# New slots for the steps of the backward softmax pass, ahead of the casts that share their engines

### What is the reference?

```python
def _segment_softmax(e, dst, num_segments):
    m = jax.ops.segment_max(e, dst, num_segments=num_segments)
    ...
    ex = jnp.exp(e - m[dst])
    denom = jax.ops.segment_sum(ex, dst, num_segments=num_segments)
    return ex / denom[dst]
...
h = jnp.maximum(_layernorm(x, axis=-1), 0.0)
x = x + _L0_gnn_ref(h, L0_gnn_W, src, dst)          # out = segment_sum((h * W)[src], dst)
...
eh = edge_h @ W_fcr.T
alpha = _segment_softmax(eh, dst, N)
agg = segment_sum(alpha * (h[src] + eh), dst)
```

### What does the change do?

VectorE's and ScalarE's step operations now stand ahead of the slot's cast, not behind it. The multiply moves up (c = 3 to 2 for the first step of a turn) or behind the next scan (c = 5 to 6 for the second). The turns, three in a row in slots 4 and 6 before, are now one in each of six slots: step st in slots 4, 5, 6, step st + 1 in slots 1, 2, 3 of the next turn; their copies and stores are spread likewise. The loads of maxima and edges are issued in other slots. The sums and the tail of a tile batch move from slot 0 to slots 1 and 3. On GpSimd the gather for the list of repeated cells comes after 8 groups of the scatter (16 before) and its additions from group 16 on (27 before).

```diff
-        GET_AT, ADD_AT = 16, 27
+        GET_AT, ADD_AT = 8, 16
...
# VectorE, for t, for c
-                    conv_at(dve, cast, 1, 0, t, c)
-                    if c == 0 and t and t % 2 == 0:
-                        for k in (t - 2, t - 1):
-                            sums_out(0, k, has[:, k:k + 1])
-                    if c == 0 and tail_at(t) is not None:
-                        tail0(tail_at(t))
...
                     elif c == 2:
                         bwd_scan(st + 1)
-                    elif c == 3:
                         bwd_mul(st)
                     elif c == 4:
                         bwd_sub(st + 1)
-                    elif c == 5:
+                    elif c == 6:
+                        if st + 2 < STEPS:
+                            bwd_scan(st + 2)
                         bwd_mul(st + 1)
-                    elif c == 6 and st + 2 < STEPS:
-                        bwd_scan(st + 2)
+                    if c == 1 and t and t % 2 == 0:
+                        for k in (t - 2, t - 1):
+                            sums_out(0, k, has[:, k:k + 1])
+                    if c == 3 and tail_at(t) is not None:
+                        tail0(tail_at(t))
+                    conv_at(dve, cast, 1, 0, t, c)
# SyncE, one turn ahead: n = t + 1
-                        if c == 0 and 2 < st + 2 < STEPS:
-                            bwd_maxima(st + 2)
-                        if c == 2 and st + 2 < STEPS:
+                        if c == 0 and st >= 2:
+                            bwd_maxima(st + 1)
+                        if c == 4:
+                            if st >= 2:
+                                bwd_maxima(st + 2)
                             bwd_edges(st + 2)
-                        if c == 4 and st + 3 < STEPS:
+                        if c == 6:
                             bwd_edges(st + 3)
-                        if c == 5 and st + 3 < STEPS:
-                            bwd_maxima(st + 3)
+            bwd_maxima(STEPS - 1)
# ScalarE
+            def turned_out(st, j):
+                h = st % 2
+                if j == 0 and st >= 2:
+                    act.wait_ge(b_st[h], 32 * (st // 2))
+                act.wait_ge(b_full, st * NB + j + 1)
+                S.activation(exo[h][:, :, 4 * j:4 * j + 4, :],
+                             flip[(st * NB + j) % 2].rearrange("p (m a c) -> p a m c", m=4, a=2),
+                             ACT.Copy).then_inc(b_free, 1)
...
+            def turned_before(st, c):
+                if c == 0:
+                    turned_out(st - 2, 2)
+                    turned_store(st - 2)
+                if c == 1:
+                    turned_out(st - 1, 0)
+                    turned_out(st - 1, 1)
+                if c == 2:
+                    turned_out(st - 1, 2)
+                if c == 4:
+                    turned_store(st - 1)
...
-                    conv_at(act, copied, 0, 0, t, c)
...
                     if c == 1:
+                        if st:
+                            turned_out(st - 1, 0)
                         exps(st)
+                        if st:
+                            turned_out(st - 1, 1)
+                    elif st:
+                        turned_before(st, c)
+                    if c == 0:
                         maxima(st + 1)
                     if c == 4:
-                        turned_out(st)
+                        turned_out(st, 0)
+                        if st + 2 < STEPS:
+                            maxima(st + 2)
                     if c == 5:
                         exps(st + 1)
-                    if c == 5 and st + 2 < STEPS:
-                        maxima(st + 2)
                     if c == 6:
-                        turned_out(st + 1)
+                        turned_out(st, 1)
+                    conv_at(act, copied, 0, 0, t, c)
# TensorE; chunk(0, t, c, ...) stays last in each slot
+            def bwd_turn(st, j):
+                w = st * NB + j
+                if j == 0:
+                    pe.wait_ge(b_xe, st + 1)
+                if w >= 2:
+                    pe.wait_ge(b_free, w - 1)
+                for n in range(2):
...
+                    elif c in (1, 2, 3):
+                        if c == 1:
+                            bwd_features(st)
+                        if st:
+                            bwd_turn(st - 1, c - 1)
+                    elif c in (4, 5, 6):
+                        if c == 4:
+                            bwd_features(st + 1)
...
+                        bwd_turn(st, c - 4)
```

More of the change, by code:

```diff
@@ L1336, in exps, with turned_store @@
                 S.activation(b_pm[st % 3], b_pm[st % 3], ACT.Exp).then_inc(b_ex, 1)
-            def turned_out(st):
-                h, b = st % 2, STEPS - 1 - st
[L1340 to L1346, removed]
+            def turned_out(st, j):
[6 more added lines that the diff above has]
+                             ACT.Copy).then_inc(b_free, 1)
+            def turned_store(st):
+                h, b = st % 2, STEPS - 1 - st
                 act.wait_ge(b_free, (st + 1) * NB)
@@ L1373, in _ @@
                     if c == 1:
+                        if st:
+                            turned_out(st - 1, 0)
                         exps(st)
+                        if st:
[3 more added lines that the diff above has]
+                    if c == 0:
                         maxima(st + 1)
                     if c == 4:
-                        turned_out(st)
+                        turned_out(st, 0)
+                        if st + 2 < STEPS:
+                            maxima(st + 2)
                     if c == 5:
                         exps(st + 1)
-                    if c == 5 and st + 2 < STEPS:
-                        maxima(st + 2)
                     if c == 6:
-                        turned_out(st + 1)
+                        turned_out(st, 1)
+                    conv_at(act, copied, 0, 0, t, c)
+            for c in (0, 1, 2, 4):
+                turned_before(STEPS, c)
             root()
@@ L1561, in bwd_features @@
                 features(st % 2, b_ea[st % 2]).then_inc(b_mm, 1)
[L1563 to L1573, removed]
+            def bwd_turn(st, j):
[5 more added lines that the diff above has]
+                for n in range(2):
+                    cols = slice(2 * j + n, SB, BL)
+                    TP(flip[w % 2][:, n * 2 * P:n * 2 * P + P], b_pm[st % 3][:, cols], ident[:, :])
+                    mm = TP(flip[w % 2][:, n * 2 * P + P:(n + 1) * 2 * P], xe[:, cols], ident[:, :])
+                mm.then_inc(b_full, 1)
             def chunk(p, t, c, width, table):
@@ L1615, in _ @@
                             fwd(t * FWD_N + FWD_AT.index(c))
[L1616 to L1621, removed]
+                    elif c in (1, 2, 3):
[6 more added lines that the diff above has]
+                            bwd_features(st + 1)
+                        if (st, c) == (0, 4):
                             pe.wait_ge(s_prep, marks["sums", 0])
-                        bwd_turns(st)
-                    elif c == 6:
-                        bwd_turns(st + 1)
+                        bwd_turn(st, c - 4)
                     chunk(0, t, c, WC, tab[0])
+            for j in range(NB):
+                bwd_turn(STEPS - 1, j)
             def layer(p, width, table, *parts):
```

### What did one profiled run look like?

The page is one execution under the profiler, slowest core; times in us unless marked ns, Lnnn a source line. Parts: engine busy times, 40 slices in busy tenths (PEclk is TensorE's granted clock), DMA queues, the critical chain, the costliest instruction groups (busy, mean ns, idle before and its releaser), DMA issues.

```text
span 11049.5 us, 128402 instructions
## 1 busy us (share of the span) xinstructions
PE 5792.4 (52%) x47490; PEld 5030.3 (46%) x47491; DVE 4712.8 (43%) x6264; ACT 3764.3 (34%) x2900; POOL 3430.3 (31%) x3416
## 2 busy tenths in 40 slices
PE   0101111111377667677999999445454555555556
PEld 0100000000255556567999899444444444444446
DVE  8830000000266666666777777232232222232236
ACT  0100000000145555556777777102223223232235
POOL 0067777777400000000000000453443443433430
PEclk8555555555698889889999999677777777777778
DMA  9731000000397777776666666233333333333346
GB/s 353 288 46 24 15 19 23 19 19 23 121 320 236 211 215 221 212 219 187 185 187 182 174 178 181 66 74 80 80 83 82 83 86 82 82 84 80 81 85 110
DMA packets 1647798, 1407.87 MB, mean 127 GB/s; under 512 B 902034, under 2 KB 1511827, under 8 KB 1646751
## 3 DMA queue, kind: packets, MB, share of 16 engines
q1 hardware_dynamic: 840469, 987.40, 30.4%
q10 hardware_dynamic: 694608, 354.86, 12.3%
q0 software_dynamic: 112128, 57.61, 3.6%
HBM read 878.67 MB, written 363.28 MB: 112 GB/s over the span
## 4 chain that ended last, share of the span: by engine, by line
another core or an unknown queue 36%; PE 29%; DVE 14%; issue 8%; ACT 7%; DMA 3%; POOL 1%; ACTq 1%; DVEq 0%; SPq 0%; POOLq 0%
PE pair L1588 17%; PE wide L1723 5%; PE wide L1549 2%; ACT u L1475 2%; ACT batch L1475 2%; DVE u L425 2%; DMA pm_d<-u 2%; DVE u L426 2%; DVE u L600 1%; DVE u L688 1%; DVE u L697 1%; PE flip L1571 1%; ACT u L1344 1%; POOL cells L1037 1%
## 5 line engine op out<-in xcount | busy, mean ns | idle before, releaser
L1588 PE MATMUL pair<-tab,u 128*128 128x192 bf16 (+1 forms) x28812 | 2749.9, 254 | 1581.4 <-issue 1566.7
L1588 PEld LDWEIGHTS pair<-tab,u 128*128 128x128 bf16 x28812 | 2535.2, 100 | 1805.6 <-issue 1735.8
L1316 ACT ACTIVATE u<-u 128x1792 bf16<-128x1792 uint8 x1278 | 2138.3, 1693 | 3332.3 <-remote 1820.2
L1070 POOL DMA_INDIRECT u<-zrows,stage x1664 | 1587.4, 954 | 3034.5 <-DVE u L831 1499.8
L600 DVE TENSOR_REDUCE u<-u 128x1792 bf16<-128x1792 uint8 x878 | 1759.2, 2017 | 1696.2 <-PE pair L1588 902.0
L1037 POOL DMA_INDIRECT cells<-val,idx x1664 | 1756.8, 1056 | 1121.2 <-issue 1113.3
L1699 PE MATMUL pair<-u 128*128 x4880 | 943.8, 350 | 553.5 <-DVE u L848 518.1
L1699 PEld LDWEIGHTS pair<-u 128*128 128x128 f32 x4880 | 854.2, 203 | 636.3 <-issue 635.8
L1009 POOL DMA_INDIRECT hi_b<-trow,gsel x24 | 22.9, 954 | 3037.1 <-DMA trow<-tab 3030.4
L1723 PE MATMUL wide<-u,batch 128*128 128x193 bf16 x4116 | 527.6, 282 | 716.4 <-ACT batch L1475 504.3
L1475 ACT ACTIVATE batch<-u 128x1792 bf16<-128x1792 uint8 x294 | 497.2, 1691 | 1126.4 <-remote 1058.8
(11 more groups left out here) (247 smaller groups left out, 4457.2 us busy)
## 6 DMA issues: line engine op xcount, KB each, us to landing
u<-cells SPq DMA_DIRECT2D x2058, 224.0 KB
cells<-zt SPq DMA_DIRECT2D x98, 1568.0 KB, 15.7
u<-in_ea SPq DMA_DIRECT2D x280, 384.0 KB, 3.7
ex_d<-u ACTq DMA_DIRECT2D x280, 384.0 KB, 4.2
u<-ex_d SPq DMA_DIRECT2D x208, 512.0 KB
pm_d<-u ACTq DMA_DIRECT2D x140, 384.0 KB
u<-pm_d SPq DMA_DIRECT2D x140, 384.0 KB, 3.5
u<-gate_d ACTq DMA_DIRECT2D x280, 96.0 KB
```

Source lines behind the costliest of these rows:

```text
L1070: pool.indirect_dma_start(out=ring3[:, slot, k, :], out_offset=None, in_=zrows, in_offset=bass.IndirectOffsetOnAxis(ap=stage[:, st, c:c + ...
L1316: return S.activation(to, of, ACT.Copy)
L1588: mm = M(acc(t // 2 * 2 + b)[:, 0:width], ring[:, q % nr, (b * CK + k) * P:(b * CK + k + 1) * P], table[:, j, 0:width], start=j == 0 and b ...
```

### How long did it take before?

| | us |
|---|---|
| time, median of 3 runs | 11082.71 |
| lowest, highest | 11079.04, 11096.41 |
| time of the profiled execution | 11051.44 |
| span of the profiled execution | 11049.5 |
| busy over the span: TensorE (PE) | 5792.4 (52%) |
| VectorE (DVE) | 4712.8 (43%) |
| ScalarE (ACT) | 3764.3 (34%) |
| GpSimd (POOL) | 3430.3 (31%) |

### What was expected?

The prediction took waiting in program order to fill the backward part's 24.2 us turn, with transfers limiting it to 18.1 at best; plus 1 to 2 us late landings, about 20; 70 turns save about 295 us: 10,790 us, 10,640 to 10,940.

### Did it help?

New time over old: 1.0087, so slower.

| | before | changed |
|---|---|---|
| time, median, us | 11090.65 (10 runs) | 11185.55 (9 runs) |
| ratio, 95% interval | 1 | 1.0087 [1.0076, 1.0098] |
| span of the profiled execution, us | 11049.5 | 11194.3 |
| backward part: first to last scan, us | 3383.3 to 5074.2 | 3402.0 to 5200.9 |
| a step (that stretch / 139), us | 12.16 | 12.94 |

The kernel is slower by 0.87%; 10,790 us had been forecast. The two profiled spans differ by 144.8 us, of which 108 lie in the backward part: 1798.9 us against 1690.9. The last forward scan starts 17 us later (3389.0 against 3372.0 us).

The account below looks back on a forecast made before the run.

Parts of the forecast that it names:

- The maxima's loads now go out when the last turn has freed their buffer: Backward part, SyncE: loads of maxima would be issued once their buffer is free, shortly before ScalarE's copy of them.
- 1 to 2 us of late landings: Backward part: time added to each turn because loads of maxima go out shortly before their copy.
- What fills the turn is waiting in program order: Backward part, no engine full: VectorE's casts idle 380.3 us on matmuls, TensorE 198.1 and 158.6 us, of 1200.
- TensorE's 7.2 us a turn: Backward part: TensorE's waits before feature matmuls and turns, 357 us of 1200; if all went, a turn would take 17.0 us.
- About 20 us a turn: Backward part: expected turn of two steps after the change, from 24.2 us; 4.2 us saved, times 70 about 295 us.
- the sum's floor of 18.1 us: Backward part: best turn the transfers would allow, suggested by the forward part's 95% busy DMA engines; 71% is worth 17.2 us.
- The strongest way to the other side: Late loads of maxima, queued with the cells', delay copy, scan and cast; slower by over 0.2% had chance 0.06.
- A few us at most: GpSimd: what the earlier gather for the list of repeated cells was expected to gain.

### Why was the prediction wrong?

The kernel is slower, by 0.87%, because loads of maxima are issued behind loads of cells (layer 0's chunks) that wait for a ScalarE cast, while ScalarE stands in front of that cast waiting for the previous load of maxima. In the changed kernel ScalarE waited 539.5 us of 1200 for these loads, 5.9 us in each of 92 steps, and before the change not at all. With only the order of SyncE's loads put back, the kernel took 0.9648 [0.9628, 0.9668] of the time before, on one chip.

- "The maxima's loads now go out when the last turn has freed their buffer" is the step that failed, and with it "1 to 2 us of late landings" a turn. In the two steps followed their buffer was free about 5 and 8 us before the issue; in 400 us SyncE waited 2.8 us for these buffers and 266.1 for those of the cells whose loads stand ahead, 242.3 of it for ScalarE's casts. The term was too small several times over: ScalarE's wait came to 11.7 us a turn. With the old order of loads it fell by 6.5 us, and the turn by 6.8. A landing time had been added once to an issue that was taken as prompt, where the issue itself hangs on ScalarE's casts behind the copy.
- "What fills the turn is waiting in program order" was right: with casts no longer ahead of the steps, VectorE's casts waited 31.2 us of 1200 for matmuls, 380.3 before, and with the old order of loads the gain was there. That TensorE's 7.2 us a turn before the feature matmuls and the turns would go was not borne out. The feature matmuls' wait for the scan vanished only while the loop held, and the turns' wait rose in the changed kernel; with the old order of loads 3.4 us a turn are left of the two, 2.7 of them the feature matmuls', as the scan there waits for the gates (147.2 us in 1000).
- "About 20 us a turn" was a fair size for the slots, partly by luck: with the old order of loads a turn took 19.1 us, with the DMA engines at 81% and no engine full, and with the maxima's loads alone moved earlier 20.7 us. The changed kernel needed 25.9 us, the one before 24.3. But the sum's floor of 18.1 us, taken from the transfers' busy share, was no fixed amount. The share was worth 17.2 us of a turn before and 15.5 us in the turn of 19.1, for the same 5.1 MB (212 and 268 GB/s). At the 312 GB/s of the forward part these bytes need about 16.5 us, an estimate from those two rates.
- The strongest way to the other side, some 5 us of waiting in each step, a turn of 25 us and about 11,140 us, was what happened: 25.9 us and 11185.55 us. It was given 6 in 100. What would have raised it stood in the diff: the copy of the maxima moved ahead of the cast in its slot, and their loads moved back, by four slots and by two, behind later cells' loads that such a cast frees.
- Neither part does it alone. The new load places in the old slots gave 0.9993 [0.998, 1.0006]; the new slots with the old places 0.9648; both together 1.0087. In the old slots a load had a median of 8.3 us from issue to copy and landed in 4.5.
- Two rivals fell. Too few buffers: three of them with earlier loads gave 0.9784, four with the loads a step ahead 0.9834. Bunching with edges and gates: with those back in their old slots the maxima landed in 5.0 us instead of 6.3, but the copy's wait stayed at 5.8 us a step and the kernel at 1.0038; with the maxima's loads alone moved earlier they landed in 5.2 us, and the kernel was cured. The gates' later places are a second, smaller cost, about 0.4 us a step in the changed kernel.
- "A few us at most" for the earlier gather: GpSimd waited 13.8 us for the rows' store and the scatter ended 21 us later, but undoing it gave 1.0075 [1.0058, 1.0092], not apart from 1.0087. Its effect stays open within that.

### What carries over to other kernels?

Follow a load backward through its issuing engine before calling it prompt: what stands ahead of it in that engine's order, which engine frees what that waits for, and whether that engine can be waiting for this very load. When a consumer is moved ahead of a cast that frees a buffer, move the load that feeds it ahead of the load that refills this buffer, or give it a step more of lead; both cured this kernel. Look for such a loop in the chain of waits, as the same few lines coming back, and count its wait in every round: here the wait fell by 6.5 us a turn and the turn by 6.8.

### What did the runs show of the hardware?

The time to land is not a property of the load. The same 384 KB of maxima took 3.5 us (median) before the change at a DMA share of 71%, 6.3 after it at 62%, 5.0 with edges and gates back in their old slots, again at 62%, 5.2 with the maxima's loads alone moved earlier, at 78%, and 7.8 into three of four buffers a step ahead, at 73%. The share does not order these times; what does is not shown.
The busy share of the DMA engines is no fixed amount either: at the same 212 GB/s it was 71% before the change and 66% with the new load places alone.
The granted clock of TensorE in 4100 to 4500 us was 0.88 before, 0.83 in the slower kernel and 0.90 in the fastest, and the feature matmuls, over 3700 to 4900 us (to 4700 in the fastest), took 570, 690 and 569 ns in these. The mean clock does not account for that alone: with edges and gates back in their old slots it was 0.83 too, and these matmuls took 645 ns. What makes up the rest is open.
